# Attention with f32 probability-value products and a bf16 row maximum subtracted by TensorE

### Which function is being tuned?

```python
qkv = x @ qkv_w.T + qkv_b
q, k, v = ...                                  # 16 heads of 16
attn = jnp.einsum('bhnd,bhmd->bhnm', q, k) * scale
attn = jnp.where(mask, attn, -1000000000.0)    # layer 1: causal
attn = jax.nn.softmax(attn, axis=-1)
out = jnp.einsum('bhnm,bhmd->bhnd', attn, v)
```

### What was edited?

The probabilities and values are now multiplied in f32: the transposed probabilities are copied once by ScalarE to one of four f32 buffers, the values go straight from PSUM to an f32 tile, and the splits into halves are gone from ScalarE, VectorE and GpSimd. The row maximum is now rounded to bf16 on writing; instead of VectorE's subtraction into SBUF, TensorE adds minus that maximum to the scores' PSUM bank by a product with the negative identity, and ScalarE's exponential reads the bank. The scores of a unit now wait until the exponential has read the bank.

```diff
-        self.vbd = sb("values", [P, TG, 2, PAIRS * 2 * VC], F16)
+        self.vbd = sb("values", [P, TG, PAIRS * 2 * VC], F32)
...
-        self.mx = sb("row_max", [P, 2, 2 * HP], F32)
+        self.mx = sb("row_max", [P, 2, 2 * HP], BF16)
+        self.negb = sb("minus_identity_bf16", [P, P], BF16)
...
+        pt32 = m.wm_h[:, :].bitcast(F32).rearrange("p (b n) -> p b n", b=4)
... GpSimd: probs_lo and v_lo removed, with their calls
-            def probs_lo(s, u):
...
-            def v_lo(n, h):
... ScalarE
             def v_copy(n, w, h):
-                if positive(2 * n - 1 + h):
-                    act.wait_ge(s_vl, 2 * n - 1 + h)
+                if positive(UG * n + 4 * h - 4):
+                    act.wait_ge(s_out, UG * n + 4 * h - 4)
...
-                v = v32[:, h].rearrange("p t (a s) c -> p t a s c", s=2)
+                v = m.vbd[:, 2 * h:2 * h + 2, :].rearrange("p t (a s c) -> p t a s c", a=PAIRS, s=2)
...
             def exp(g, u, parity):
...
+                if positive(UG * g + u - 1):
+                    act.wait_ge(s_tfull, UG * g + u - 1)
                 p = m.scores[:, u % 2, :]
+                ps = m.psum[:, S_BANK[u % 2], :]
                 if not masked:
-                    act.activation(p, p, ACT.Exp, scale=SM_SCALE).then_inc(s_prob, 1)
+                    act.activation(p, ps, ACT.Exp, scale=SM_SCALE).then_inc(s_prob, 1)
...
             def probs_copy(s, u):
...
-                act.activation(pt32[:, u % 2, :], m.psum[:, T_BANK, :], ACT.Copy).then_inc(s_t32, 1)
-
-            def probs_hi(s, u):
...
+                act.activation(pt32[:, u % 4, :], m.psum[:, T_BANK, :], ACT.Copy).then_inc(s_t32, 1)
... TensorE, in scores
                 if positive(UG * g + u - 1):
-                    pe.wait_ge(s_sub, UG * g + u - 1)
+                    pe.wait_ge(s_prob, UG * g + u - 1)
...
+            def less_max(g, u):
+
+                pe.wait_ge(s_max, UG * g + u + 1)
+                pe.matmul(m.psum[:, S_BANK[u % 2], :].rearrange("p (a k) -> p a k", k=SEQ), m.negb[:, :],
+                          m.mx[:, u % 2, :].unsqueeze(2).to_broadcast([P, 2 * HP, SEQ]), start=False, stop=True,
+                          skip_group_check=True).then_inc(s_sub, 1)
... in heads
-                    for i, (ph, vh) in enumerate(((0, 0), (0, 1), (1, 0))):
-                        last = pe.matmul(out, pt[u % 4][:, ph, p * P:(p + 1) * P],
-                                         m.vbd[:, t, vh, pair * 2 * VC:(pair + 1) * 2 * VC],
-                                         start=(i == 0), stop=(i == 2))
+                    last = pe.matmul(out, pt32[:, u % 4, p * P:(p + 1) * P],
+                                     m.vbd[:, t, pair * 2 * VC:(pair + 1) * 2 * VC], start=True, stop=True)
... in the body
                     probs_t(s, u)
+                    unit = ahead(s, u, 1)
+                    if unit and not (s.first and u == 0):
+                        less_max(*unit[:2])
                     unit = ahead(s, u, 2)
                     if unit:
                         scores(*unit)
... VectorE: v_hi and less_max removed, with their calls
-            def v_hi(n, h):
...
             def row_max(g, u):
 
                 dve.wait_ge(s_scores, UG * g + u + 1)
+                if positive(UG * g + u - 1):
+                    dve.wait_ge(s_sub, UG * g + u - 1)
...
-            def less_max(g, u):
...
```

More of the change, by code:

```diff
@@ L237, in _ @@
             pool.wait_ge(s_pool, 7)
-            pool.memset(m.vbd[:, :, :, :].rearrange("p t h n -> p (t h n)").bitcast(F32), 0.0).then_inc(s_pool, 1)
-            v = m.vbd[:, :, 0, :].rearrange("p t (a s c) -> p t a s c", a=PAIRS, s=2)
+            pool.memset(m.vbd[:, :, :].rearrange("p t n -> p (t n)"), 0.0).then_inc(s_pool, 1)
+            v = m.vbd[:, :, :].rearrange("p t (a s c) -> p t a s c", a=PAIRS, s=2)
             for ab in range(2):
@@ L362, in _ @@
             dve.tensor_copy(m.identb[:, :], m.identf[:, :])
+            dve.tensor_scalar(m.negb[:, :], m.identf[:, :], -1.0, None, ALU.mult)
             dve.tensor_tensor(m.pick[:, :], m.identf[:, 0:KD], m.identf[:, LO_ROW:LO_ROW + KD], ALU.add)
@@ L629, in attention @@
         s_t32 = sem("probs_t_copied")
-        s_th = sem("probs_t_hi")
-        s_tl = sem("probs_t_lo")
         s_v32 = sem("values_copied")
-        s_vh = sem("values_hi")
-        s_vl = sem("values_lo")
-        s_zero = sem("constants_set")
         s_out = sem("heads_full")
@@ L810, in body @@
                         shift(s.g + 2)
-                    probs_lo(s, u)
                     if u == 4 and s.has_next2:
@@ L815, in body @@
                         normalise(s.g + 2, u)
-                    for name, g in fills(s, u):
-                        if name[0] == "V":
-                            v_lo(g, int(name[1]))
             groups(pool, body)
@@ L850, in v_copy @@
             def v_copy(n, w, h):
-                if positive(2 * n - 1 + h):
-                    act.wait_ge(s_vl, 2 * n - 1 + h)
+                if positive(UG * n + 4 * h - 4):
+                    act.wait_ge(s_out, UG * n + 4 * h - 4)
                 ps = full(w).rearrange("p (t a c) -> p t a c", t=2, a=PAIRS)
-                v = v32[:, h].rearrange("p t (a s) c -> p t a s c", s=2)
+                v = m.vbd[:, 2 * h:2 * h + 2, :].rearrange("p t (a s c) -> p t a s c", a=PAIRS, s=2)
                 for ab in range(2):
                     r = slice(ab * SEQ, (ab + 1) * SEQ)
-                    last = act.activation(v[r, :, :, ab, :], ps[r], ACT.Copy)
+                    last = act.activation(v[r, :, :, ab, 0:2 * HD], ps[r], ACT.Copy)
                 last.then_inc(s_v32, 1)
@@ L865, in exp @@
                 act.wait_ge(s_sub, UG * g + u + 1)
+                if positive(UG * g + u - 1):
+                    act.wait_ge(s_tfull, UG * g + u - 1)
                 p = m.scores[:, u % 2, :]
+                ps = m.psum[:, S_BANK[u % 2], :]
                 if not masked:
-                    act.activation(p, p, ACT.Exp, scale=SM_SCALE).then_inc(s_prob, 1)
+                    act.activation(p, ps, ACT.Exp, scale=SM_SCALE).then_inc(s_prob, 1)
                     return
                 v = p.rearrange("p (a s k) -> p a s k", a=HP, s=2)
+                pv = ps.rearrange("p (a s k) -> p a s k", a=HP, s=2)
                 for ab in range(2):
                     seq = 2 * (u // 2) + ab
-                    last = act.activation(v[:, :, ab, :], v[:, :, ab, :], ACT.Exp,
+                    last = act.activation(v[:, :, ab, :], pv[:, :, ab, :], ACT.Exp,
                                           scale=m.gscale[:, parity, seq:seq + 1])
@@ L879, in probs_copy @@
                 act.wait_ge(s_tfull, n + 1)
-                if positive(n - 1):
-                    act.wait_ge(s_tl, n - 1)
-                act.activation(pt32[:, u % 2, :], m.psum[:, T_BANK, :], ACT.Copy).then_inc(s_t32, 1)
-            def probs_hi(s, u):
-                n = UG * s.g + u
-                act.wait_ge(s_t32, n + 1)
                 if positive(n - 3):
                     act.wait_ge(s_out, n - 3)
-                act.activation(pt[u % 4][:, 0, :], pt32[:, u % 2, :], ACT.Copy).then_inc(s_th, 1)
+                act.activation(pt32[:, u % 4, :], m.psum[:, T_BANK, :], ACT.Copy).then_inc(s_t32, 1)
             def heads_hi(w, tt):
@@ L903, in _ @@
                     k_hi(g, lead_work(f"K{c}", g), c)
-            act.wait_ge(s_zero, 1)
             def body(s):
@@ L911, in body @@
                         exp(*unit)
-                    probs_hi(s, u)
                     if u == 4 and s.has_next2:
@@ L1000, in scores @@
                                          k_st[parity][0:ROWS, pair, seq * SEQ:(seq + 1) * SEQ],
-                                         start=masked, stop=True, skip_group_check=not masked)
+                                         start=(masked and p == 0 and ab == 0), stop=False,
+                                         skip_group_check=True)
                 last.then_inc(s_scores, 1)
+            def less_max(g, u):
[3 more added lines that the diff above has]
+                          skip_group_check=True).then_inc(s_sub, 1)
             def probs_t(s, u):
@@ L1016, in heads @@
                 n = UG * g + u
-                pe.wait_ge(s_th, n + 1)
-                pe.wait_ge(s_tl, n + 1)
+                pe.wait_ge(s_t32, n + 1)
                 if u % 4 == 0:
-                    pe.wait_ge(s_vh, 2 * g + u // 4 + 1)
-                    pe.wait_ge(s_vl, 2 * g + u // 4 + 1)
+                    pe.wait_ge(s_v32, 2 * g + u // 4 + 1)
                 if positive(n - 1):
@@ L1081, in _ @@
                         scores(0, u, 0)
+                    for u in range(2):
+                        less_max(0, u)
                 fill(name, g, g, take(lead_work(name, g), last_reader(LEAD[:n], name)))
@@ L1238, in _ @@
                 first_normalise(g)
-                if g == 0:
-                    dve.memset(m.wm_l[:, :].bitcast(F32), 0.0).then_inc(s_zero, 1)
```

(5 more changed lines are left out.)

### What does the profiler show before the change?

The page is one execution under the profiler, slowest core; times in us unless marked ns, Lnnn a source line. Parts: engine busy times, 40 slices in busy tenths (PEclk is TensorE's granted clock), DMA queues, the critical chain, the costliest instruction groups (busy, mean ns, idle before and its releaser), DMA issues. The chain is left out here.

```text
span 1830.2 us, 38718 instructions
## 1 busy us (share of the span) xinstructions
PE 1539.6 (84%) x12760; PEld 962.3 (53%) x12760; DVE 1489.8 (81%) x3384; ACT 945.8 (52%) x1707; POOL 823.5 (45%) x688
## 2 busy tenths in 40 slices
PE   4277877877776999999976888888888599999998
PEld 3156665655664444445433566666666344444454
DVE  7668888989896888888865899999999677777775
ACT  2167878787784333333214777777777322333332
POOL 5157676777762411111112787777876311111110
PEclk9689999999998999999997999999999799999999
DMA  8233333242431000000004243243343000000001
GB/s 280 50 74 86 77 80 86 70 94 61 104 76 44 4 1 0 0 0 0 0 1 98 63 101 86 69 102 71 85 93 86 24 12 24 23 23 23 23 23 35
DMA packets 89259, 103.00 MB, mean 56 GB/s; under 512 B 17698, under 2 KB 63588, under 8 KB 89188
## 3 DMA queue, kind: packets, MB, share of 16 engines
q1 hardware_dynamic: 89188, 102.09, 22.3%
HBM read 18.13 MB, written 8.40 MB: 14 GB/s over the span
## 5 line engine op out<-in xcount | busy, mean ns | idle before, releaser
L1437 ACT ACTIVATE stacked_qk<-psum,vectors 128x512 f32<-128x512 f32 x256 | 176.1, 688 | 339.0 <-PE psum L1473 337.0
L1473 PE MATMUL psum<-modulated,mlp_w_hi 128*128 128x512 f16 x1024 | 264.5, 381 | 8.3 <-DVE mlp_w_lo L531 8.3
L1486 PE MATMUL psum<-stacked_qk,mlp_w_hi 128*128 128x512 f16 x1024 | 268.0, 379 | 0.0
L1380 POOL TENSOR_TENSOR normed_or_scaled<-normed_or_scaled,modulation 128x512 f32<-128x512 f32 x64 | 65.8, 1049 | 351.0 <-DVE normed_or_scaled L1551 351.0
L798 POOL TENSOR_TENSOR probs_t<-mlp_w_hi,probs_t 128x512 f16<-128x512 f32 x128 | 148.1, 1157 | 160.1 <-ACT probs_t L889 160.1
L798 POOL TENSOR_TENSOR mlp_w_hi<-mlp_w_hi 128x512 f16<-128x512 f32 x128 | 148.3, 1159 | 95.5 <-ACT mlp_w_hi L889 95.3
L1159 DVE TENSOR_REDUCE row_max<-psum 128x8 f32<-128x512 f32 x256 | 174.9, 683 | 15.7 <-PE psum L999 14.5
L1583 DVE TENSOR_TENSOR stacked_qk<-stacked_qk 128x512 f16<-128x512 f32 x256 | 177.3, 693 | 8.8
L1167 DVE TENSOR_TENSOR scores<-psum,row_max 128x512 f32<-128x512 f32 x256 | 176.4, 689 | 1.0
L1010 PE MATMUL psum<-identity_f,scores 128*128 128x128 f32 x1024 | 158.6, 278 | 20.9 <-ACT scores L873 14.4
L882 ACT ACTIVATE mlp_w_hi<-psum 128x512 f32<-128x512 f32 x256 | 153.1, 598 | 43.4 <-PE psum L1010 40.5
(11 more groups left out here) (157 smaller groups left out, 3322.6 us busy)
## 6 DMA issues: line engine op xcount, KB each, us to landing
stacked_qk<-split_qk SPq DMA_DIRECT2D x384, 128.0 KB, 2.3
stacked_qk<-split_qk SPq DMA_DIRECT2D x384, 64.0 KB, 2.0
x_tokens<-in_x SPq DMA_DIRECT2D x4, 2048.0 KB, 9.3
out_x<-x_tokens SPq DMA_DIRECT2D x16, 512.0 KB, 2.9
split_qk<-in_L_cond_ada_w SPq DMA_DIRECT2D x1, 1536.0 KB, 12.5
stacked_qk<-in_L_cond_Wada SPq DMA_DIRECT2D x2, 768.0 KB, 10.2
split_qk<-in_L_cond_fc_w SPq DMA_DIRECT2D x1, 1024.0 KB, 5.5
stacked_qk<-in_L_cond_fc_w SPq DMA_DIRECT2D x1, 1024.0 KB, 4.8
```

Of the source, the lines that this page charges most:

```text
L1437: act.activation(act32[:, b % NG, :], m.psum[:, b % H_BANKS, :], func, bias=m.vcol(bias1, b), scale=1.0 / MLP_SCALE).then_inc(s_act, 1)
L1473: last = pe.matmul(m.psum[:, b % H_BANKS, :], w_1(w, k, b), m.ht[:, s.parity, h, k, :], start=(i == 0), stop=(i == len(terms) - 1))
L1486: last = pe.matmul(m.psum[:, Y_BANK[fo], :], w_2(w, j, fo), hid[:, h, j, :], start=(j == 0 and i == 0), stop=(j == JM - 1 and i == 2))
```

### How fast was the old version?

| what | value |
|---|---|
| median time (3 runs) | 1830.51 us (1828.42 to 1833.7) |
| span of the profiled execution | 1830.2 us |
| TensorE busy | 1539.6 us, 84% |
| VectorE busy | 1489.8 us, 81% |
| ScalarE busy | 945.8 us, 52% |
| GpSimd busy | 823.5 us, 45% |
| TensorE waits for GpSimd's values (L1029 on L805), 1100 to 1300 us | 9.7 us |
| TensorE waits for VectorE's gated outputs (L1059 and L944 on L1204), same stretch | 8.2 and 3.0 us |
| TensorE waits for VectorE's query split (L944 on L1132), same stretch | 7.9 us |

### What happened to the run time?

Run time went down by 0.57%.

| | before | after |
|---|---|---|
| median (5 runs each) | 1832.72 us | 1823.33 us |
| lowest to highest | 1828.42 to 1835.86 | 1819.12 to 1823.38 |
| span of the profiled execution | 1830.2 us | 1817.6 us |

The ratio after to before is 0.9943, with a 95% interval of 0.9928 to 0.9959: a gain of about 10 us, half of the 20 us forecast. The page after, its first part, shows what the change did to the engines.

A forecast was written before the change was run, and what follows sets the result against it. VectorE bounded both attentions before and TensorE after; TensorE's work plus 0.15 us of waiting made units of 3.53 and 3.57 us, summing to -13 us, taken as -20 with a cheaper f32 product: 1810 us, range 1770 to 1868.

The forecast's parts named there:

- the 20 us forecast: Whole kernel: likeliest case 20 us faster, 1810 us; chance of faster by over 0.3% was 0.58.
- That TensorE becomes the bound: Both attention stages: TensorE, working about 3.38 and 3.42 us a unit, replaces VectorE as the bound.
- the 1.0 us of the prediction: VectorE, both attentions: loses subtraction (0.69 us a unit) and value cast (1.17 us per four units), falling to some 2.3 us.
- That VectorE had bound the stage: Both attentions before the change: VectorE is the fullest engine, 176.7 and 186.8 of 200 us, and stops bounding.
- an exception: GpSimd's work was called off the path, except the TensorE wait of 9.7 us per 57 units for the values, which goes.
- The price of the f32 products: TensorE: four f32 products a unit take 0.60 us, between 0.47 and 0.90, adding 0.20 over the f16 ones.
- The waits left to TensorE: Both attentions: 0.15 us a unit left for gated outputs, query splits and row maxima.
- The fear that the maximum is needed a unit too early: Slower side: TensorE waits for the maximum and f32 loads set the pace; 3.75 us a unit, near 1870 us; slower 0.32.
- TensorE's old work: TensorE's work per unit before the change, both attentions: 2.97 and 3.01 us.
- The sum: Units of 3.53 and 3.57 us against 3.70 and 3.50: 128 x (-0.17 + 0.07) = -13 us.
- a slightly cheaper f32 product makes the likeliest case -20 us: Last step: an f32 product slightly cheaper than assumed moves the sum from -13 us to -20 us.
- The split between the layers: Per unit, the first layer's attention gains 0.17 us and the second's loses 0.07 us.

### Why was the prediction right in its direction and wrong in its size?

The main cause of the measured outcome is that the two parts of the change do not add. The f32 products alone take 47 us off (1783.8 us against 1830.8, ratio 0.9741); the subtraction, moved at the same time to a TensorE that those products had filled, gives about 39 us back (1823.3 us, ratio 0.9943). With the subtraction's product cut from 512 to 64 columns and every wait left in place, the kernel took 1784.8 us, so the loss is the 0.22 us that the product holds TensorE in each of 256 units. With it a group of eight units took 29.2 us in attention 1, without most of it 27.7, and 28.2 in the kernel before.

**That TensorE becomes the bound** was right. It was busy for 160 and 172 us of 200 in the two attentions and is busy for 200 of 200 in both; VectorE fell from 177 and 187 to 147 and 141. That is 0.7 us a unit and not the 1.0 us of the prediction, which took off recorded lengths that in part overlap (before, in attention 0, they add up to 195 us where VectorE was busy for 177); it changed nothing, as VectorE no longer bound.

**That VectorE had bound the stage** was only part of it. VectorE was the fullest engine, 177 and 187 us of 200. With only its subtraction moved to TensorE it fell to 79% and 78%, and the kernel gained 10 us: in attention 1 TensorE waited about 2.2 us less a group, and the product moved to it added 1.8 us of work. A second limit stood beside VectorE, the chain through the split halves: ScalarE copies, VectorE casts, GpSimd subtracts the low half of the values, and TensorE waits for it once a group, 1.4 us in attention 1. The kernel before with that GpSimd step left out took 1783.4 us, 50 us less, with all of VectorE's work in place. The prediction saw this wait, named it an exception and gave it no term of its own. The f32 products removed the whole chain and VectorE's cast with it, and with them alone TensorE's waits in these stretches fell from 40 and 29 us to 2 and none; that is why they gain although they lengthen TensorE's work by 0.55 us a unit. How the gain divides between the GpSimd step and the rest was not measured.

**The price of the f32 products** was mis-sized, and this is the term that failed. The prediction gave them 0.60 us a unit, between 0.47 if columns set the pace and 0.90 if the load does. They take 0.92 us, where the twelve f16 ones took 0.37. A run with 33 instead of 66 columns took 0.90 us for the same eight records. The trace before had 0.113 us a record at 128 columns; 0.60 was a guess between the bounds, while no row showed that a record with its own f32 load can go faster. The loads of the eight records start (0.97 - 0.19)/7 = 0.111 us apart, those of the twelve f16 products (0.44 - 0.10)/11 = 0.031 us. The Trainium skill, "TensorE: Matmul & The Clock Gate", section "LDWEIGHTS (loading the stationary operand)", states that a weight load takes its columns divided by 1.2 in ns, an estimate of 107 ns for 128 columns; the f32 loads of this trace agree, with 111 ns. Its section "Weight-path perf modes" says that the fast weight load is on for 128 weights whose type is not FP32; the trace agrees, the f16 loads being 3.6 times closer together.

**The waits left to TensorE** were taken as 0.15 us a unit, also for the row maximum. There are none in the lists of waits in the middle of either attention: ScalarE, VectorE and GpSimd have so much room that everything is ready in time. The fear that the maximum is needed a unit too early did not come true.

**TensorE's old work** was counted too high. The prediction took it from busy shares, 2.97 and 3.01 us a unit. In the changed kernel a group takes 27.93 and 29.22 us without a wait, so a unit takes 3.49 and 3.65; less the 0.77 us of new work, 2.72 and 2.88 remain. The recorded length of the last matmul ahead of each wait, which is longer than its pace, and in attention 0 the lower clock are in the busy share; this reason is argued, not shown.

**The sum.** The errors cancel: 0.35 us a unit too little for the products (0.20 against 0.55), 0.15 too much for waits, and 0.25 and 0.13 too much for the old work. So the forecast lengths of a unit, 3.53 and 3.57 us, lie near the measured 3.49 and 3.65 by luck. In the middle of a stage, at the full clock on both sides, the change brought 29.04 - 27.93 = 1.11 us a group in attention 0 and cost 29.22 - 28.19 = 1.03 in attention 1: over 16 groups each 18 us gained and 16 lost, nearly nothing. Forecast were 0.17 us a unit gained and 0.07 lost; 0.14 and 0.13 were measured there. The stages themselves gained 28.0 us and lost 11.6, and the difference lies at their starts and ends and, in attention 0, in the clock. So the total gain hung on terms that the forecast did not have, and its sign too was in part luck. The step that failed is the price of the products, and with it the last step, "a slightly cheaper f32 product makes the likeliest case -20 us": the product was dearer, not cheaper, 0.92 us for eight records instead of 0.60, and the forecast gain was twice the measured one. The split between the layers, a gain in attention 0 and a loss in attention 1, was right: attention 0 had more idle time on TensorE to give.

**The clock** was not in the sum. It has two levels, 1.2 and 2.4 GHz. Two groups of attention 0 of the kernel before, with the same instructions:

```profile
213.30:242.34 29.04, 22.91 (x278) 17.32 (x279) 26.54 (x58) 23.12 (x48) 21.92 (x19) 1.00 0.35 82
...
242.34:272.44 30.10, 24.42 (x278) 18.40 (x279) 25.90 (x58) 23.11 (x48) 21.91 (x19) 0.94 0.34 79
```

The second has a stretch at the lower level, right behind a wait of 1.6 us for GpSimd's values:

```profile
259.74 0.82 PE L1029 MATMUL psum<-values,probs_t 128*128 128x66 f16 x12 [1.62 <-POOL values L805]
260.37 1.09 PE L1040 MATMUL psum<-identity_f,heads_out 128*128 128x128 f32 x4
```

The twelve f16 products hold TensorE for 0.63 us there instead of 0.37. In other groups the same wait left the clock as it was. Five groups of attention 0 took 29.9 to 30.3 us instead of 29.0, and the start of the stage, up to the first transposes of gated outputs, took 52.4 us before and 43.8 after. From 110 to 520 us the granted clock was 0.96 before and is 1.00 after:

```profile
110.00:520.00 410.00, 327.72 (x3840) 246.75 (x3838) 360.35 (x785) 318.57 (x634) 301.04 (x249) 0.96 0.34 79
```

```profile
110.00:520.00 410.00, 408.28 (x3741) 328.22 (x3740) 301.20 (x689) 275.63 (x558) 113.51 (x108) 1.00 0.37 87
```

The first row is of the kernel before, the second of the changed one. An estimate from them: 0.96 means about 410 x 0.04 x 2 = 33 us at the lower level, which cost at most half of that, 16 us. With 18 of the 28 us found in groups at the full clock, some 10 us are left for the clock and for the stage's start and end together. In attention 1 the clock was at 0.99 to 1.00 both times, and no such gain hides the loss there. The Trainium skill, "TensorE: Matmul & The Clock Gate", section "HAM oscillation — how this bites in real kernels", describes kernels in which TensorE waits between its bursts of matmuls and its clock drops again and again; the pair of rows agrees, with 0.96 where TensorE was idle for 20% of the stretch and 1.00 where it was idle for less than 1%. Idle time alone does not decide it: with the GpSimd step left out of the kernel before, TensorE was idle for 17% of this stretch, and the clock was at 0.99.

### What carries over to other kernels?

The fullest engine on average need not be what binds: here an engine at 93% stood beside a once-a-group wait, and leaving out the step waited for was worth 50 us with that engine's work untouched; the list of TensorE's waits showed that wait first. Two changes that each remove a limit can both spend the same engine's slack: measure each alone, and put work on an engine only while it has idle time left after the other. An f32 product with few columns is paid by its two records of 0.11 us each, as far apart as their weight loads, whether it moves 33, 66 or 128 columns. Work moved onto another engine is paid there: here 2.2 us a group of waits went, and 1.8 us of product came.

### What was not expected of the hardware?

- The f32 records' pace did not move with the columns: 0.113 us at 128 columns, 0.115 at 66 and (1155.82 - 1154.92)/8 = 0.112 at 33.
- Leaving out a GpSimd step of 2.06 us that runs twice a group shortened a group by 1.6 and 1.2 us on the kernel before, about the length of the wait for it, and by 2.1 and 2.3 us once VectorE was relieved, more than the wait. With the clock of attention 0, which rose too, that came to 50 and 65 us. Why it is more than the wait in the second case is open.
- TensorE was busy for 200 of 200 us with the long and with the short subtraction, and yet a group took 29.22 us with the one and 27.73 with the other: a full busy share does not say how much work is in it.
- A wait of TensorE of 1.6 us was followed by the lower clock in one group and not in the group before it: 0.63 us for the twelve f16 products behind it in the one, 0.38 in the other.
